# A two-layer kernel on one core: the second layer's first half moves beside the last expert units of the first

**Profile.** The page is one execution under the profiler, slowest core; times in us unless marked ns, Lnnn a source line. Parts: engine busy times, 40 slices in busy tenths (PEclk is TensorE's granted clock), DMA queues, the critical chain, the costliest instruction groups (busy, mean ns, idle before and its releaser), DMA issues.

```text
span 357.5 us, 7544 instructions
## 1 busy us (share of the span) xinstructions
PE 286.1 (80%) x1977; PEld 245.1 (69%) x1977; DVE 236.2 (66%) x775; ACT 193.1 (54%) x492; POOL 182.9 (51%) x182
## 2 busy tenths in 40 slices
PE   8889999999998999999999995000088889788850
PEld 6576655779997899999999995000045768677740
DVE  5999772227775556565555652399999676887772
ACT  2385844467776666666656663023157846645630
POOL 1200777777777466666666767188353100234350
PEclk9999999999999999999999998555569869999995
DMA  6970122114411033333333210760000042353401
GB/s 202 294 309 0 47 90 77 54 60 113 105 55 53 31 92 89 90 88 106 94 86 91 82 49 21 237 232 0 0 1 3 0 119 71 87 141 91 119 30 59
DMA packets 27017, 31.90 MB, mean 89 GB/s; under 512 B 4816, under 2 KB 20306, under 8 KB 26848
## 3 DMA queue, kind: packets, MB, share of 16 engines
q1 hardware_dynamic: 22656, 22.96, 22.4%
q0 software_dynamic: 4320, 8.47, 7.1%
HBM read 19.85 MB, written 12.01 MB: 89 GB/s over the span
## 4 chain that ended last, share of the span: by engine, by line
PE 51%; DVE 30%; issue 7%; POOL 4%; ACT 3%; DMA 3%; SPq 1%; DVEq 1%; POOLq 0%
PE PS L448 13%; PE PS L460 7%; DVE XA L718 5%; POOL yc_scratch L1504 4%; PE PS L377 4%; PE PS L390 4%; PE PS L416 4%; DVE ST L707 3%; PE PS L366 3%; PE PS L368 3%; DVE F L1028 3%; PE PS L646 3%; DVE SH L1031 2%; PE PS L670 2%; DVE XG L1087 2%
## 5 line engine op out<-in xcount | busy, mean ns | idle before, releaser
L1504 POOL DMA_INDIRECT yc_scratch<-YS,XS x71 | 69.8, 983 | 35.5 <-issue 21.2
L448 PE MATMUL PS<-XG,XT 128*128 128x128 f32 x568 | 75.0, 275 | 0.1
L448 PEld LDWEIGHTS PS<-XG,XT 128*128 128x128 f32 x568 | 69.1, 192 | 0.3 <-DVE XT L914 0.3
L1495 POOL DMA_INDIRECT xs_scratch<-XA,POS x32 | 31.4, 982 | 30.0 <-issue 30.0
L914 DVE COPY XT<-WE 128x512 f32 x71 | 31.0, 436 | 23.5 <-issue 21.1
L1266 ACT ACTIVATE EP<-PS 128x256 f32<-128x256 f32 x71 | 27.0, 383 | 35.5 <-PE PS L448 35.5
L905 DVE TENSOR_TENSOR EP<-EP,PS 128x256 f32<-128x256 f32 x71 | 29.9, 421 | 22.3 <-PE PS L460 16.0
L460 PE MATMUL PS<-WE,EP 128*128 x284 | 43.4, 276 | 0.9 <-DVE EP L905 0.9
L590 PE MATMUL PS<-C,XA 128*128 128x128 f32 x32 | 6.6, 342 | 42.1 <-DVE XA L718 42.1
L460 PEld LDWEIGHTS PS<-WE,EP 128*128 128x128 f32 x284 | 37.3, 192 | 1.4 <-issue 1.4
L1495 POOL DMA_INDIRECT xs_scratch<-XB,POS x32 | 31.3, 979 | 9.8 <-issue 9.8
(11 more groups left out here) (177 smaller groups left out, 650.9 us busy)
## 6 DMA issues: line engine op xcount, KB each, us to landing
XS<-xs_scratch SPq DMA_DIRECT2D x71, 65.0 KB
XS<-in_w SPq DMA_DIRECT2D x16, 258.0 KB, 2.7
WE<-in_we SPq DMA_DIRECT2D x1, 3072.0 KB, 14.2
X<-in_x SPq DMA_DIRECT2D x16, 128.0 KB, 2.9
XB<-yc_scratch SPq DMA_DIRECT2D x8, 256.0 KB, 4.7
FT<-yc_scratch SPq DMA_DIRECT2D x8, 256.0 KB, 6.2
out<-X SPq DMA_DIRECT2D x16, 128.0 KB, 2.5
yc_scratch<-YS,XS POOLq DMA_INDIRECT x71, 2.5
```

The costliest lines, as they stand in the source:

```text
L448: m = e.matmul(PS[k][:, f * 128:(f + 1) * 128], WC[:, u % 4, f * 128:(f + 1) * 128], XG[:, g % 2, j * 128:(j + 1) * 128], start=True, stop ...
L1495: e.indirect_dma_start(out=xs, out_offset=bass.IndirectOffsetOnAxis(ap=POS[:, s, t:t + 1], axis=0), in_=T[:, t, :], in_offset=None, bounds ...
L1504: e.indirect_dma_start(out=yc, out_offset=bass.IndirectOffsetOnAxis(ap=XS[:, g % 4, j, 128:129].bitcast(U32), axis=0), in_=YS[:, u % 8, :] ...
```

**Timings so far.**

- median of 3 runs: 361.3 us (360.1 to 361.9)
- the profiled execution: 359.58 us
- its span, first to last instruction: 357.5 us
- PE busy: 286.1 us (80%)
- DVE busy: 236.2 us (66%)
- ACT busy: 193.1 us (54%)
- POOL busy: 182.9 us (51%)
- mean granted TensorE clock: 0.91

**Task.**

```python
# layer 0
s = softmax(f @ f.T + distance_bias) @ f        # f = xn @ W.T + b, per sequence of 256
g = silu(shared(xn) + sum over the token's top 2 of 8 experts: w * (silu(xn @ gate) * (xn @ up)) @ down)
x = x + s * g
# layer 1, per sequence of 256 tokens
w = xn @ Wqkv.T                                  # 16 heads of 8
Pi = softmax over heads of (sum over d of (w / norm over tokens)^2 * temp)
attn = 1 / (1 + (Pi / sum over tokens of Pi) . w^2)
s = (-(w * Pi) * attn) @ Wout.T + bout
sel = argmax(softmax(gelu(xn[last] @ Wp1 + bp1) @ Wp2 + bp2))     # one expert per sequence
h = gelu(xn @ W1[sel] + b1[sel]);  r = h @ W2[sel] + b2[sel]
g = silu(xn + 0.3 * (r @ Wo + bo))
x = x + s * g
```

**Patch.**

1. **Order of the units.** The units now come in three groups: the whole units of the first 16 tiles, then exactly one unit of each expert (which takes all that the first 16 tiles have left), then the rest. So after unit 38 (`DONE = 39`) everything of chunks 0 to 3 is scattered. The tables of `experts` grow from 16 to 24 entries, with three more small DVE steps.
2. **Collection in two parts.** `collect(0)` on SP waits for units up to 38 and loads chunks 0 to 3; it stands after `fetch(54)`. `collect(1)` loads the rest after unit 70.
3. **PSUM sums.** `add_up(c)` on PE replaces `end0`: three fp32 matmuls 128x512 with the identity (SH, first result, second result) into one bank; ACT's Silu reads the bank. `gate_s` (two 128x512 operations on DVE) replaces POOL's multiply and the add. bout and bo are put into PSUM by one bf16 matmul of 512 columns (`bias_row`) ahead of `out1` and of each chunk's `ff_out`, from three bf16 rows.
4. **Smaller rewrites.** `spread` is now a true fp32 matmul with 129 columns (identity and a column of ones, which gives the sum over the tokens) from an unnormalised copy that ACT makes (`expand`); DVE reads the bank directly (`dots`, `attn_out`). The factor attn goes into Wout (`weigh_out`, ACT, two 128x128 per chunk), the gate is Silu and not Tanh, POOL does no arithmetic any more. The experts are chosen in two groups of eight sequences. An expert's biases come by a DMA of their own, and there are five weight buffers in place of four.
5. **One order.** From unit 34 on, each engine's stream is one long written-out list that mixes units, layer 1 of chunks 0 to 3, and then both halves of layer 1. From unit 36 (`BESIDE`) on `gate_up` has two banks (0, 1) and waits for `hidden(u-2)`, `down_e` has bank 5 alone and waits for the copy of unit u-1; banks 2, 3, 4 and 7 serve layer 1.

The core of the diff, first PE (the lists are cut after some lines):

```diff
 	    def gate_up(u):
 		g, j = divmod(u, 4)
-		k = u % 3
+		k = u % 3 if u < BESIDE else u % 2
...
+		if u >= BESIDE:
+		    e.wait_ge(s_hhe, u - 1)
...
 	    def down_e(u):
-		k = (5, 7)[u % 2]
+		k = (5, 7)[u % 2] if u < BESIDE else 5
...
-		    e.wait_ge(s_ys, u - 1)
+		    e.wait_ge(s_ys, u - 1 if u < BESIDE else u)
...
+	    def bias_row(k, i):
+		e.matmul(quarters(k), ROWS3[:, :], BR[:, i, :].unsqueeze(1).broadcast_to([128, 4, 128]),
+			 start=True, stop=False)
+	    def add_up(c, k, free=None, n=0):
+		e.wait_ge(d_yt[c], 32)
...
+		e.matmul(quarters(k), ident, four(SH, c), start=True, stop=False)
+		e.matmul(quarters(k), ident, results(c, 0), start=False, stop=False)
+		e.matmul(quarters(k), ident, results(c, 1), start=False, stop=True).then_inc(p_acc, 1)
...
+		    m = e.matmul(PS[k][:, i * 129:(i + 1) * 129], PXP[c % 2][:, h, i * 128:(i + 1) * 128], C[:, 0:129], start=True, stop=True)
...
+	    gate_up(51)
+	    add_up(0, 2, s_hhe, BESIDE)
+	    down_e(48)
+	    gate_up(52)
+	    add_up(1, 3)
...
```

SP and ACT:

```diff
+	    collect(0)
+	    for u in range(DONE + 16, NU):
+		fetch(u)
+	    collect(1)
+	    expert1(0)
...
+	    gate(55)
+	    root1(0)
+	    root1(1)
+	    down_e(52)
+	    gated(3, 7)
...
```

More of the change, by code:

```diff
@@ new lines, in _ @@
+            down_e(65)
+            gate_up(69)
+            down_e(66)
+            gate_up(70)
+            down_e(67)
+            heads(1, 3, s_w, 1)
+            down_e(68)
+            down_e(69)
+            down_e(70)
+            turn1(2, 4, s_xt1, 2)
+            turn1(3, 2, s_ctr, 1)
+            proj(2, 7, s_w, 2)
+            spread(0, 6, s_xg, 18)
+            spread(1, 0, s_hhe, 71)
+            choose1(0, 1, s_hhe, 71)
+            proj(3, 3, s_ctr, 2)
+            spread(2, 5, s_ys, 71)
@@ new lines, in _ @@
+            proj(7, 2, s_ctr, 6)
+            ff_out(4, 3, s_w, 7)
+            heads(6, 4, s_lt, 2)
+            ff_out(5, 3)
+            ff_out(6, 6, s_ot, 8)
+            ff_out(7, 6)
+            heads(7, 4, s_ctr, 7)
+            spread(8, 7, s_rt, 7)
+            spread(9, 3, s_t, 3)
+            spread(10, 0, s_rt, 8)
+            ff_up(8, 2, s_w, 8)
+            out1(2, 4, s_ctr, 8)
+            ff_up(9, 6, s_t, 4)
+            spread(11, 7, s_ot, 9)
+            ff_up(10, 1, s_end, 1)
@@ new lines, in _ @@
+            stats1(5)
+            gate_s(7)
+            stats1(6)
+            ff_out(0, 7)
+            stats1(7)
+            dots(4, 5)
+            norm1(4)
+            attn_out(4, 5)
+            norm1(5)
+            ff_out(1, 7)
+            norm1(6)
+            dots(5, 2)
+            norm1(7)
+            weigh(4)
+            attn_out(5, 2)
+            attention(2)
+            center(4, 3)
+            dots(6, 2)
+            weigh(5)
+            attn_out(6, 2)
+            dots(7, 6)
@@ new lines, in _ @@
+            center(5, 2)
+            weigh(6)
+            sel_logits(1, 4)
+            attn_out(7, 6)
+            attention(3)
+            center(6, 4)
+            share(4)
+            ff_out(2, 3)
+            weigh(7)
+            select(1)
+            share(5)
+            center(7, 4)
+            dots(8, 7)
+            ff_out(3, 6)
+            dots(9, 3)
+            attn_out(8, 7)
+            dots(10, 0)
+            end(0, 1)
+            attn_out(9, 3)
+            end(1, 5)
@@ L1461, in _, with gate1 @@
[L1461 to L1471 removed]
+            def gate1(c):
+                e.wait_ge(s_t, c + 1)
+                e.activation(four(F, c), four(F, c), ACT.Silu, bias=0.0, scale=1.0).then_inc(s_g1, 1)
@@ new lines, in _ @@
+            turn1(4, 3)
+            ff_up(6, 6)
+            ff_down(5, 0)
+            ff_up(7, 4)
+            squares(4, 3)
+            turn1(5, 6)
+            keep(4, 3)
+            turn1(6, 4)
+            squares(5, 6)
+            weigh_out(2)
+            keep(5, 6)
+            turn1(7, 4)
+            squares(6, 3)
+            choose1(1, 4)
+            keep(6, 3)
+            soft(4)
+            squares(7, 2)
+            ff_down(6, 7)
+            sel_exp(1)
+            ff_down(7, 0)
```

1103 lines of the change are left out of this document (725 added, 378 removed).

**Estimate beforehand.** Prediction: PE bounds the units, DVE's layer-1 preparation leaves PE waiting. 167.99 + 69.4 + 26.5 + 65.8 + 2.6 + 6.7 = 339.0 us span; plus 2.1 around it and 1.7 to the median, 342.8 us; range 331 to 355.

**After the run.** Run time went down by 5.8%.

The changed kernel takes **339.7 us** (median of 4 runs, 339.18 to 339.93), the kernel before in the same comparison 360.7 us (359.69 to 361.9). The ratio is 0.9415, with a 95% interval of 0.938 to 0.9449. The profiled execution took 339.93 us, with a span of 338.1 us.

What follows compares the result with a forecast made beforehand.

Steps and rivals of the forecast that it cites:

- One of the prediction's own signs of being wrong: End of the units: a last `down_e` after 245 us would show the forecast wrong; 235 to 240 was expected.
- Term 1: Up to unit 36: no change, `gate_up(36)` at 167.99 us; the added DVE steps cost at most 1.5 us.
- Term 2: Units with layer 1 beside them: 51.6 + 14.6 + 3.2 = 69.4 us, to 237.4.
- the two banks: Units from 36 on: `gate_up(u)` waits for `hidden(u-2)`, 1.1 to 1.3 us, hidden under 1.8 us of PE work.
- The two table loads at the end: ACT at the units' end: two loads ahead of copies of units 69 and 70 delay PE by 2.6 us.
- The stalled units: Units beside layer 1: late `hidden(u-2)` stops `gate_up(u)`; some 24 us later if nothing is hidden, 367 us; chance 0.04.
- Term 3: Last `down_e` to first `ff_up`: 19.8 us plus 6.7 for a half-speed clock, 26.5 us, to 263.9.
- Term 4: PE from first `ff_up` on: 59.7 work, 4.1 wait before `ff_up(8)`, 2.0 half clock; 65.8 us, to 329.7.
- The rival that the engines get in each other's way: Last stage: PE, DVE and ACT fail to mesh in one fixed order, giving 347 to 357 us; chance 0.20.
- Term 5: The end: 2.6 us from PE's last matmul, then 6.7 us from DVE's last instruction to the span's end, unchanged.
- Each switch drains: ACT's table changes: a drain of about 1.38 us added to each, giving 349 to 357 us; chance 0.05.
- The collection: Early loads of chunks 0 to 3: hidden before `add_up(0)`; as rival, 8 us late gives 351 us, chance 0.03.

Runs made afterwards that it cites:

- the last comparison: Changed kernel with register loads one unit ahead (331.35 us) against the same with units' steps ahead of layer 1 (345.53 us); units took 68.65 and 55.46 us.
- the units-first run: Changed kernel with all unit steps on PE, DVE and ACT put ahead of layer 1's steps: 354.50 us, ratio 0.9834.
- e2: Changed kernel with DVE's register load in `choose_w` moved ahead of its wait for `gate_up(u-4)`: 336.96 us, ratio 0.9343.
- e6: Changed kernel with three banks for `gate_up` and two for `down_e` kept until unit 47: 339.43 us, ratio 0.9415.
- both runs with filling: Changed kernel, register loads one unit ahead, plus 18 unused matmuls around the units' end: 332.09 us; the same with 60 instead of 48 at the start: 329.67 us.
- the run with POOL at the end: Changed kernel plus one POOL write of a constant's column, waiting for the seventh of eight last sums: 345.44 us, ratio 0.9613.

**Why the prediction was right, and where not.**

342.8 us was predicted and 339.7 measured, inside the range; the span was 0.9 us below the sum. That closeness is partly luck: terms 1 and 2 were 10.8 us too short together, terms 3, 4 and 5 11.7 too long (6.3, 0.9, and 0.3 + 4.1). One of the prediction's own signs of being wrong came true: the last `down_e` ended at 248.22, after 245.

- **Term 1, nothing.** `gate_up(36)` starts at 169.21. The 167.99 of the chain is where the matmul ahead of it ends; its start in the timeline before is 167.83, so it comes 1.4 us later, of which 0.45 is `down_e(34)`, which now stands ahead of it. Within the 1.5 us allowed.
- **Term 2, 69.4 us: mis-sized by 9.6.** From 169.21 to the last `down_e`'s end at 248.22 it took 79.0. The step that failed is "the two banks": 1.1 us of loop, 1.3 with the copy, against 1.8 us of PE work, "with 0.5 us to spare". It counted the steps that rows show and left out two that they do not, since a register load is no busy time: the earlier trace rows has the plain unit's 0.32 us of issue ahead of the copy, and I took it for a fixed handover that would not grow. Measured are 0.72 and 0.95 us at the two loads, against 0.10 and nothing once they stood early. From the end of `gate_up(42)` (180.83) to the start of `gate_up(44)` (183.30) the loop took 2.5 us. The price of the two loads in this term is 76.70 - 68.65 = 8.1 us. The rest of the step's reasoning stands: DVE's 40 us and ACT's pieces were hidden, as the 13.2 us of the last comparison show. The two table loads at the end were priced at 2.6 us, as if both stood ahead of a copy that PE waits for; only the first does. PE was idle for 1.16 + 0.65; since a `down_e` waits 0.65 for the copy with no load there as well (the last two of the units-first run), they cost 0.5.
- **The stalled units as a rival** (0.04, and 24 us at worst) were the right mechanism with the wrong cause. `gate_up(u)` did stop for `hidden(u-2)`, by 0.4 to 0.7 us in every second unit, but already in "11 to 13", where no layer 1 stands beside the units, and not for DVE's work there. One longer wait, 1.54 us at 218.67, is in the units-first run too (1.77), with nothing beside.
- **Term 3, 26.5 us: 20.2.** The 19.8 without the clock was good: 18.45 and 18.46 with the clock held. The 6.7 for the clock was too much. It fell once, for some 3 us, which cost 1.7 (20.16 against 18.45), and PE was busy for 18.93 of 20 us, where before it was for 24.0 of 67. In the runs e2 and e6 it held without filling and fell near 302 us instead, around the wait before `ff_up(8)`; in both runs with filling it held in both places. That is two profiles each way, so the filling isn't shown to be needed.
- **Term 4, 65.8 us: 64.9**, from 268.38 to 333.23. The rival that the engines get in each other's way fell: PE was busy for 61.64 of 65 us, 95%. Its premise was too high: DVE was busy for 42.7 us there and not 58, ACT for 48.2 and not 54. The wait before `ff_up(8)` was 1.67 us and not 4.1, and the clock's 2.0 us did not come; PE's own work was 1.9 us more than the 59.7, so that here too errors cancel.
- **Term 5.** The last steps took 2.3 us for 2.6. Then "6.7 us, unchanged" was wrong: 2.6, and the run with POOL at the end shows that POOL's arithmetic, which the change removed, was what held the end.
- **Each switch drains.** ACT's next piece, here the square root, follows a load at once: 244.06 + 1.28, and 245.36. Behind each of the fourteen loads after the first Silu the next piece of ACT starts 1.28 to 1.30 us after the load's start, so the rival's 0.05 went to nothing. By the Trainium skill ("ScalarE: Activation LUTs", What ACT_TABLE_LOAD costs) each switch has it; this trace doesn't agree, as the earlier trace rows had said.
- **The collection.** `add_up(0)` starts at 196.38, right behind `gate_up(51)` (195.49 and its place of 0.89): not late, as forecast.

The gain itself: 15.4 us by the medians, 12.6 to 13.1 in the compared stretch, are the overlap (units first against the changed kernel). The rest of the 21 is what remains once nothing is overlapped, 361.64 to 354.50, with 4.1 of it at POOL's end. How it divides between PSUM sums, early collection and the order behind was not tried.

**What to carry to other kernels.**

A wait that never fell due hides what stands behind it. Before shortening a rotation of buffers, list everything that the engine does between the wait and its first useful instruction, register loads included, and move it ahead; here that gave 8 us, over a third of what the change itself gave, and an extra bank gave 1.9 us in the stretch and nothing in the median. And compare stretches between marks in an engine's order and not whole times, when a run's beginning varies by more than the effect.

**What the runs showed of the hardware.**

- A register load behind a semaphore's wait appears in no busy time. It cost 0.6 us on DVE (0.72 against 0.10 from the event to the copy): 0.31 for the load itself, and 0.19 for the register step behind it with small ones after. On PE the start came 0.95 us behind the event it waited for, and with the load early the waiting went away. The Trainium skill gives a floor of about 600 ns for one `tensor_load` ("DMA: Bandwidth & Descriptors", Latency and other measured facts). This trace doesn't agree: a `TENSOR_LOAD` of this kernel took 0.31 us in the median on both engines.
- The span ended 8.7 us after POOL's last arithmetic in two kernels (7.6 and 6.7 us after DVE's), and 2.6 us after DVE's last add where POOL had done nothing for 80 us.
- The granted clock does not fall at the same place in each execution of one kernel. Unedited, `turn_x(10)` came at 171.52 us with 1.00 up to there, and at 176.19 us with 0.63 and 0.50 in the stretches from 24 to 32 us. Of the thirteen profiles with 48 filling matmuls, in nine of the ten in which PE idled longest ahead of its first transposes (1.14 to 2.24 us) the clock fell before 32 us; in the three in which it idled least (0.67 to 0.93) it did not. The nine are also those whose 48 filling matmuls took the least time (6.77 to 7.44 us, against 7.55 to 8.32), so that the idle time isn't shown to be the cause. With 60 filling matmuls and no idle time the one profile fell to 0.69 at 24 to 28 us; in both profiles with 18 behind the units there was no fall there.
